# One transfer instead of two for each unit's spread weights, and two small jobs moved from VectorE to ScalarE

## What was changed

Experts are reordered on the host, in the up weights, the down weights and the selection matrix alike, so that a unit's partitions 0 to 63 belong to two experts whose rows are neighbours in the HBM tensor `by_expert`, and partitions 64 to 127 to the next two. One transfer then fills a unit's 128 partitions with 2 KB each. Before, two transfers filled 64 partitions each, in two pieces of 1 KB. The four permutation matrices `PERM` and the copy `xne` of transposed x out of PSUM are made on ScalarE. The estimates and the offsets of `plan()` change too, so all lists get another order.

```diff
-        put(("perm", g), "dve", 0.41, ("ld", "small"), ("ld", "wsm"))
+        put(("perm", g), "act", 0.49, ("ld", "small"), ("ld", "wsm"))
...
-        put(("xne", w), "dve", 0.33, ("xnt", w))
+        put(("xne", w), "act", 0.29, ("xnt", w))
...
-                put(("bc", w, u), "sp", 1.0, ("cst", w))
+                put(("bc", w, u), "sp", 1.2, ("cst", w))
...
-SWITCH = {("rows", "full"): 0.12, ("rows", "columns"): 0.05, ("full", "rows"): 0.1}
+SWITCH = {("rows", "full"): 0.12, ("rows", "columns"): 0.14, ("full", "rows"): 0.1, ("full", "columns"): 0.1, ("columns", "full"): 0.1}
...
-TOGETHER, BOTH = 0.15, 0.08
+TOGETHER, BOTH = 0.3, 0.04
...
-        by_expert = nc.dram_tensor("by_expert", [NE, WIN], f32, kind="Internal").ap()
+        by_expert = nc.dram_tensor("by_expert", [NU - 1, 2, 2, WIN], f32, kind="Internal").ap()
...
-                    sp.dma_start(by_expert, CS[:, :]).then_inc(s_cst, 16)
+                    sp.dma_start(by_expert.rearrange("u h n t -> (u h n) t"), CS[:, :]).then_inc(s_cst, 16)
...
-                    for half in range(2):
-                        e0 = 2 * UNIT_CHUNKS[u][0] + half
-                        sp.dma_start(WB[64 * half:64 * half + 64, u - 1, :].rearrange("p (n t) -> p n t", n=2),
-                                     by_expert[e0:e0 + 3:2, :].partition_broadcast(INTER)).then_inc(s_wb[u], 16)
+                    sp.dma_start(WB[:, u - 1, :], by_expert[u - 1].rearrange("h n t -> h (n t)").unsqueeze(1).to_broadcast([2, INTER, BANK])).then_inc(s_wb[u], 16)
...
+                elif kind == "perm":
+                    g, = k
+                    act.wait_ge(s_ld["wsm"], 16)
+                    act.wait_ge(s_ld["small"], 16)
+                    ins = act.activation(PERM[:, g, :, :].rearrange("p a r -> p (a r)"), SMALL[:, 0:4 * P], ACT.Copy, scale=group_sel[:, g:g + 1])
...
+                elif kind == "xne":
+                    act.wait_ge(S["xnt"], N("xnt", *k))
+                    ins = copy(XNT[:, k[0], :], single("xnt", *k)[:, 0:WIN])
...
-                        dve.wait_ge(s_wb[u], 2 * 16)
+                        dve.wait_ge(s_wb[u], 16)
...
+    placed = np.arange(NE).reshape(NU - 1, 2, 2).transpose(0, 2, 1).reshape(-1)
+    up = np.concatenate([d["L0_ffn_up_w"][placed].reshape(NE * INTER, C), d["L0_ffn_shared_up_w"]], 0).T
+    down = np.concatenate([d["L0_ffn_down_w"][placed].transpose(0, 2, 1).reshape(NE * INTER, C), d["L0_ffn_shared_down_w"].T], 0)
```

More of the change, by code:

```diff
@@ L155, in work @@
                 eng = evac_engine(w, t)
-                put(("rep", w, gp, t), "pe", 0.74 if eng == "act" else 0.63, ("low", w, t), ("perm", 2 * gp + 1), ("ld", "rows" if w == 0 else "rows1"))
+                put(("rep", w, gp, t), "pe", 0.72 if eng == "act" else 0.62, ("low", w, t), ("perm", 2 * gp + 1), ("ld", "rows" if w == 0 else "rows1"))
                 put(rows_task(w, gp, t), eng, 0.49 if eng == "act" else 0.63, ("rep", w, gp, t), ("ld", "rows" if w == 0 else "rows1"))
@@ L162, in work @@
         put(("tq", w), "pe", 2 * f32mm(P), ("xne", w), ("ld", "wsm"))
-        put(("tlg", w), "dve", 0.75, ("tkve", w), ("tq", w))
+        put(("tlg", w), "dve", 0.78, ("tkve", w), ("tq", w))
         for g in range(NG):
@@ L287 @@
 BIAS = {
[3 rows of a table removed]
[L291 to L326, removed]
@@ L327 @@
-    ('wpc', 0): -32.8, ('wr', 0): 46.1, ('wr', 1): 45.8, ('x1', 0): 99.4, ('x1', 1): 112.5, ('x1s', 0): -40.2, ('x1s', 1): -42.6, ('x512', 0): 27.1,
-    ('x512', 1): -26.4, ('xc', 0): 142.3, ('xc', 1): 6.3, ('xcT', 0): 28.9, ('xcT', 1): -197.6, ('xhe', 0): -43.2, ('xhe', 1): 110.3,
-    ('xle', 0): 74.9, ('xle', 1): 80.5, ('xne', 0): 13.3, ('xne', 1): -39.4, ('xnt', 0): -67.4, ('xnt', 1): -67.3, ('xs', 0): 172.3, ('xs', 1): 70.6,
-    ('xse', 0): -18.4, ('xse', 1): 52.8, ('yst', 0): -71.8, ('yst', 1): 27.5,
[5 rows of a table added]
@@ new lines @@
+    ('dn', 1, 4): -85.0, ('et', 0): 52.6, ('et', 1): -23.7, ('exp', 0): 72.5, ('exp', 0, 0): 26.6, ('exp', 0, 1): -93.3, ('exp', 0, 2): 44.9,
+    ('exp', 0, 3): -27.1, ('exp', 1): -72.1, ('exp', 1, 0): 65.4, ('exp', 1, 1): -182.6, ('exp', 1, 2): -1240.2, ('exp', 1, 3): 4.7,
+    ('expa', 0): 14.2, ('expa', 0, 0): 85.5, ('expa', 0, 1): -74.6, ('expa', 0, 2): 87.4, ('expa', 0, 3): 92.0, ('expa', 1): -60.8,
+    ('expa', 1, 0): -21.8, ('expa', 1, 1): 52.0, ('expa', 1, 2): 285.6, ('expa', 1, 3): -30.3, ('experts', 0): 170.5, ('experts', 1): 202.3,
@@ new lines @@
+    ('fin', 0): -56.5, ('fin', 1): 50.0, ('ghigh', 0): 102.2, ('glow', 0): -37.3, ('groups', 0): 35.9, ('groups', 1): 25.4, ('groups2', 0): -81.1,
+    ('groups2', 1): 28.5, ('had', 0): 137.1, ('had', 0, 0): -73.9, ('had', 0, 1): -29.7, ('had', 0, 2): 39.1, ('had', 0, 3): 247.5,
+    ('had', 0, 4): -64.3, ('had', 1): 12.7, ('had', 1, 0): 68.5, ('had', 1, 1): 15.7, ('had', 1, 2): 5.6, ('had', 1, 3): -74.3, ('had', 1, 4): 183.1,
+    ('high', 0): 112.4, ('high', 1): -57.6, ('identr', 0): 19.5, ('logits', 0): -6.9, ('logits', 1): -61.1, ('low', 0): 9.1, ('low', 1): 5.8,
@@ new lines @@
+    ('mT', 0): -175.2, ('mT', 0, 0): 97.4, ('mT', 0, 1): -212.6, ('mT', 1): 246.9, ('mT', 1, 0): -192.8, ('mT', 1, 1): -64.0, ('madd', 1): 95.3,
+    ('madd', 1, 0): 55.4, ('madd', 1, 1): 155.1, ('max', 0): -272.1, ('max', 0, 0): 354.9, ('max', 0, 1): 2.4, ('max', 0, 2): 22.9,
+    ('max', 0, 3): 87.8, ('max', 1): -236.0, ('max', 1, 0): 889.1, ('max', 1, 1): -117.6, ('max', 1, 2): -40.8, ('max', 1, 3): -19.9,
+    ('mfin', 0): -52.4, ('mfin', 0, 0): -138.7, ('mfin', 0, 1): 81.0, ('mfin', 1): -48.9, ('mfin', 1, 0): 85.5, ('mfin', 1, 1): -81.4,
@@ new lines @@
+    ('oT', 0): 56.8, ('oT', 1): -58.8, ('oevac', 0): 109.8, ('oevac', 1): -12.4, ('pace', 0): 121.2, ('pace', 1): 89.1, ('pace', 2): -0.1,
+    ('pace', 3): 86.8, ('pairs', 0): -76.3, ('pairs', 1): -84.8, ('perm', 0): 50.3, ('perm', 1): -207.0, ('perm', 2): 34.1, ('perm', 3): 53.5,
+    ('pj', 0): 97.3, ('pj', 1): -552.8, ('pjT', 0): 32.5, ('pjT', 1): -45.9, ('proj', 0): -54.2, ('proj', 1): -110.9, ('pv', 0): -69.7,
+    ('pv', 0, 0): 65.7, ('pv', 0, 1): 87.7, ('pv', 1): -1457.5, ('pv', 1, 0): 120.5, ('pv', 1, 1): 101.2, ('qb', 0): -8.2, ('qb', 0, 0): 33.9,
@@ new lines @@
+    ('qb', 0, 1): -70.9, ('red', 0): 36.8, ('red', 0, 0): -95.4, ('red', 0, 1): 14.4, ('red', 0, 2): -84.8, ('red', 0, 3): 74.2, ('red', 1): -15.2,
+    ('red', 1, 0): 55.2, ('red', 1, 1): 134.9, ('red', 1, 2): 115.4, ('red', 1, 3): 116.3, ('relu', 0): -65.4, ('relu', 0, 0): -31.4,
+    ('relu', 0, 1): -81.3, ('relu', 0, 2): -6.0, ('relu', 0, 3): 220.2, ('relu', 0, 4): 111.2, ('relu', 1): 32.9, ('relu', 1, 0): 85.1,
+    ('relu', 1, 1): 12.7, ('relu', 1, 2): -165.8, ('relu', 1, 3): -32.4, ('relu', 1, 4): 174.4, ('rep', 0): -63.3, ('rep', 0, 0): 80.7,
@@ new lines @@
+    ('rep', 1): 55.9, ('rep', 1, 0): -358.3, ('rows_act', 0): -68.7, ('rows_act', 0, 0): -153.0, ('rows_act', 1): 253.1, ('rows_act', 1, 0): 94.4,
+    ('rr', 0): 39.0, ('rr', 1): 95.7, ('rr2', 0): -53.9, ('rr2', 1): -506.1, ('rstd', 0): -78.0, ('rstd', 1): -89.7, ('sch', 1): -21.0,
+    ('scl', 1): 74.7, ('sco', 0): 18.8, ('sco', 1): 202.1, ('score', 0): -102.7, ('score', 1): 116.4, ('sel', 0): 28.2, ('sh', 0): -1078.3,
+    ('sh', 1): 179.6, ('split', 0): -20.1, ('split', 0, 0): 19.5, ('split', 0, 1): -8.1, ('split', 1): -44.4, ('split', 1, 0): 68.0,
@@ new lines @@
+    ('split', 1, 1): 57.4, ('sqa', 0): -370.0, ('sqa', 0, 0): -4.1, ('sqa', 0, 1): -139.5, ('sqa', 0, 2): 53.3, ('sqa', 0, 3): -21.4,
+    ('sqa', 0, 4): 63.8, ('sqa', 1): -24.2, ('sqa', 1, 0): 109.4, ('sqa', 1, 1): 52.5, ('sqa', 1, 2): 37.6, ('sqa', 1, 3): -38.4, ('sqa', 1, 4): 89.8,
+    ('sqx', 0): 153.4, ('sqx', 1): 18.0, ('stats', 0): 219.7, ('stats', 1): -51.3, ('tailw', 0): -35.8, ('tailw', 1): -61.1, ('td', 0): 64.5,
+    ('td', 1): 46.0, ('tkv', 0): -73.0, ('tkv', 1): 27.5, ('tkve', 0): 26.9, ('tkve', 1): -54.8, ('tlg', 0): -60.3, ('tlg', 1): -31.6,
@@ new lines @@
+    ('tq', 0): 53.3, ('tq', 1): -185.9, ('up', 0): 44.7, ('up', 0, 0): -119.3, ('up', 0, 1): 166.5, ('up', 0, 2): -173.6, ('up', 0, 3): 66.9,
+    ('up', 0, 4): -42.9, ('up', 1): -6.6, ('up', 1, 0): 122.2, ('up', 1, 1): -373.0, ('up', 1, 2): -8.9, ('up', 1, 3): -62.8, ('up', 1, 4): -69.8,
+    ('var', 0): 178.5, ('var', 1): 86.6, ('vch', 0): -48.8, ('vch', 1): -19.3, ('vev', 0): 70.9, ('vev', 1): 47.3, ('vr', 0): -76.2, ('vr', 1): 50.7,
+    ('vs', 0): 67.3, ('vs', 1): 6.9, ('wb', 1): 15.2, ('wb', 1, 0): 44.1, ('wb', 1, 1): 157.5, ('wb', 1, 2): -70.6, ('wb', 1, 3): 18.4,
@@ new lines @@
+    ('wb', 1, 4): 22.8, ('whigh', 0): -67.5, ('whigh', 1): -153.5, ('whigh', 2): 151.6, ('whigh', 3): -222.6, ('whigh', 4): -119.1,
+    ('whigh', 5): -378.7, ('wlow', 0): 53.1, ('wlow', 1): -113.0, ('wlow', 2): -31.1, ('wlow', 3): 103.7, ('wlow', 4): 56.9, ('wlow', 5): -57.5,
+    ('wpc', 0): 78.9, ('wr', 0): -56.3, ('wr', 1): 80.3, ('x1', 0): -42.9, ('x1', 1): 72.8, ('x1s', 0): -109.6, ('x1s', 1): -105.6, ('x512', 0): -3.8,
```

(20 more changed lines are left out.)

## The program it belongs to

```python
x = x + attn(layernorm(x))      # x is (4, 1024, 128), 16 heads of 8
x = x + ffn(layernorm(x))
# in ffn, with combine (T, 32) the weights of the 6 experts chosen for a token:
h = relu2(einsum('th,eih->tei', x, up_w))     # 32 experts, 64 rows each
h = h * combine[:, :, None]
moe_out = einsum('tei,ehi->th', h, down_w)
out = moe_out + relu2(x @ shared_up_w.T) @ shared_down_w.T
```

## The kernel as it stood

| | before |
|---|---|
| device time, median of 3 runs | 106.16 us (105.32 to 106.2) |
| the profiled execution's own time | 105.47 us |
| its span, slowest core (core 4) | 103.7 us |
| spans of the eight cores | 100.7 to 103.7 us |
| TensorE matmul busy, core 4 | 96.3 us (93%) |
| VectorE busy, core 4 | 67.2 us (65%) |
| ScalarE busy, core 4 | 59.4 us (57%) |
| VectorE idle ahead of `had` (L1294), on the transfer into `WB` | 7.0 us in 8 waits |
| transfers into `WB` | 16 of 128 KB, median 3.9 us from issue to landing |
| mean granted TensorE clock, core 4 | 0.984 |

### One profiled run, no edit

One profiled execution on the slowest core, in us unless ns is written; L12 is line 12 of the kernel. 1 busy time (PEld: TensorE's weight loads), 2 busy tenths in 40 slices (PEclk: granted clock), 3 DMA queues, 4 the chain that ended last, 5 costly groups with the idle time before them and its releaser, 6 DMA issues.

```text
span 103.7 us, 2515 instructions; the slowest of 8 cores (100.7 to 103.7 us)
## 1 busy us (share of the span) xinstructions
PE 96.3 (93%) x930; PEld 76.0 (73%) x930; DVE 67.2 (65%) x190; ACT 59.4 (57%) x111; POOL 19.6 (19%) x48
## 2 busy tenths in 40 slices
PE   5997999999999999999999999999539999999990
PEld 2376788777876656668987656768449999989980
DVE  5529894697968898682889995441650328889301
ACT  0350657797583839735998989972010299991000
POOL 5030310102999930103000104000000110100000
PEclk9999999999999999999999999999985999999999
DMA  1898990000000000000000026669200000010001
GB/s 54 143 298 290 327 331 28 9 0 0 0 6 0 0 6 3 0 6 0 3 0 0 19 93 173 149 178 183 40 0 0 0 9 0 0 50 0 6 0 51
DMA packets 4252, 6.37 MB, mean 61 GB/s; under 512 B 624, under 2 KB 3728, under 8 KB 3984
## 3 DMA queue, kind: packets, MB, share of 16 engines
q1 hardware_dynamic: 3440, 4.37, 15.0%
q10 hardware_dynamic: 800, 1.84, 6.3%
HBM read 5.91 MB, written 0.29 MB: 60 GB/s over the span
## 4 chain that ended last, share of the span: by engine, by line
PE 69%; DMA 12%; SPq 10%; DVE 2%; issue 2%; ACT 1%; DVEq 0%
PE ring L1075 13%; PE sums_ps L1092 10%; SPq L653 9%; DMA SMALL<-in_small 6%; DMA WB<-by_expert 5%; PE sums_ps L903 5%; PE ring L879 4%; PE ring L976 4%; PE ring L894 3%; PE sums_ps L935 3%; PE ring L1082 2%; PE ring L889 2%; PE ring L874 2%; PE ring L989 2%; PE ring L979 2%
## 5 line engine op out<-in xcount | busy, mean ns | idle before, releaser
L1239 DVE TENSOR_REDUCE MXR<-ring 128x2 f32<-128x256 f32 (+3 forms) x32 | 24.6, 816 | 3.9 <-PE ring L879 3.9
L793 ACT ACTIVATE PT<-ring 128x768 f32<-128x768 f32 (+1 forms) x24 | 20.4, 881 | 3.2 <-PE ring L894 3.1
L1092 PE MATMUL sums_ps<-WDN,HID 128*128 128x128 f32 x128 | 16.9, 286 | 0.0
L1092 PEld LDWEIGHTS sums_ps<-WDN,HID 128*128 128x128 f32 x128 | 15.9, 200 | 0.8 <-issue 0.8
L835 ACT ACTIVATE HID<-ring 128x512 f32<-128x512 f32 x18 | 10.4, 595 | 2.5 <-PE ring L1075 2.1
L903 PE MATMUL sums_ps<-PT,VA 128*32 128x256 f32 (+1 forms) x192 | 11.1, 350 | 0.0
L1075 PE MATMUL ring<-XH,WUH 128*128 128x256 f32 x36 | 10.9, 301 | 0.0
L839 ACT ACTIVATE HID<-HID 128x512 f32<-128x512 f32 x18 | 10.5, 623 | 0.1
L1075 PE MATMUL ring<-XL,WUH 128*128 128x256 f32 x36 | 10.1, 280 | 0.0
L1294 DVE TENSOR_TENSOR HID<-HID,WB 128x512 f32<-128x512 f32 x8 | 5.5, 692 | 7.0 <-DMA WB<-by_expert 7.0
L1075 PE MATMUL ring<-XH,WUL 128*128 128x256 f32 x36 | 10.0, 279 | 0.0
(11 more groups left out here) (157 smaller groups left out, 176.3 us busy)
## 6 DMA issues: line engine op xcount, KB each, us to landing
WB<-by_expert SPq DMA_DIRECT2D x16, 128.0 KB, 3.9
HID<-in_up SPq DMA_DIRECT2D x1, 1152.0 KB, 13.4
WDN<-in_down ACTq DMA_DIRECT2D x1, 1152.0 KB, 13.3
X<-in_x SPq DMA_DIRECT2D x1, 256.0 KB, 6.5
out<-X1S SPq DMA_DIRECT2D x2, 128.0 KB, 1.7
ROWS<-in_rows ACTq DMA_DIRECT2D x1, 224.0 KB, 6.0
WSM<-in_wsm ACTq DMA_DIRECT2D x1, 194.0 KB, 6.0
SMALL<-in_small SPq DMA_DIRECT2D x1, 136.0 KB, 5.7
```

The source lines that it names most:

```text
L793: ins = act.activation(PT[:, m % NPT, 2 * (j % 2):2 * (j % 2) + 2, 0:cols], pair("exp", *k)[:, :, 0:cols], ACT.Exp, scale=SCALE)
L1092: ins = pe.matmul(dsum[:, WIN * w + P * i:WIN * w + P * i + P], HID[:, w, u, WIN * n + P * i:WIN * n + P * i + P], WDN[:, j, :], start=(u ...
L1239: ins = dve.reduce_max(MXR[:, i, pair_heads(j)], pair("max", *k)[:, :, at:at + cols], AX.X)
```

## Expected

The prediction took TensorE, busy 93% of the span, as the bound except where it starves. It summed 2.5 us from the late wait and 0.7 us from the prologue to 3.2 us, forecasting 103.0 us, range 101.0 to 105.2 us.

## Timing with the edit

Slower: a run takes 33.3% more time than it did.

The change makes the kernel a third slower: a median of 142.47 us (141.17 to 146.5) against 106.14 us (105.32 to 106.2), four executions each, a ratio of 1.333 with a 95% interval of 1.322 to 1.344.

The account below looks back on a forecast made before the run.

Parts of the forecast that it names:

- eight issues of the same price, about 0.65 us each, [...] and with its 5.3 us to land: SyncE's spreading transfers: last issued near 64.7 instead of 69.3 us, landing near 70 us, 4.6 us sooner.
- The rival named for the slower side: Reordered lists put ScalarE's new work ahead of what TensorE needs; stall and lower clock give 107.4 us; slower by over 1%: 0.08.
- the wait: TensorE's late starvation behind the spreading transfers, until 76.7 us, leaves the path; 2.5 us counted of 4.3 us.
- the 2.8 us: TensorE's idle time around the late wait for the weights, before four microseconds at clock 0.63 costing another 1.5 us.
- 0.7 us from the prologue: VectorE, without the first permutation matrix, applies the norm TensorE awaits up to 1.1 us sooner; 0.7 us counted.

## Looking back

### Why the prediction was wrong

The prediction said 103.0 us, 3.2 us faster than before. Measured were 142.47 us against 106.14 us.

**The cause of the loss.** The new transfer is written as 2 groups (two neighbouring experts' rows each) of 64 copies, so its outermost dimension is 2, and 2 of the 16 DMA engines carry it. The DMA share during the spread was 0.13, or 2 in 16, at 49 GB/s, and the spread took 46.1 us from the first issue to the last product instead of 15.1 us. Four runs fix it. With only this transfer put into the kernel before, it took 138.97 us against 105.11 us. With the new lists kept and the two old transfers put back, it took 108.29 us. With 4 groups instead of 2 the share was 0.26 to 0.27 and the rate 97 to 102 GB/s. With 64 groups (the rows of two experts laid on alternate partitions, so that the copies come outermost) the same bytes, pieces and number of transfers ran at 320 GB/s, and the changed kernel took 107.21 us.

No piece is slow by itself. A 2-KB packet takes 84 ns (median) with 2, with 4 and with 64 groups; what changes is how many are under way at once: 2, 4, and 15.7 on average. 2 KB in 84 ns are 24.4 GB/s, and the measured 49 GB/s over 2 and 98 GB/s over 4 are some 24.5 GB/s an engine. The three shapes change the number of groups and the copies in a group together (2 of 64, 4 of 32, 64 of 2), so no run parts these two.

The Trainium skill, page "DMA: Bandwidth & Descriptors", section "Why a DMA increments its semaphore by 16 and not by 1", states that the number of engines is the largest one up to 16 that divides the slowest dimension, leaving out dimensions of size 1, of both sides of the transfer. By that rule 2 and 128 give 2 engines, 4 and 128 give 4, 64 and 128 give 16. The traces agree: the DMA share was 0.13, 0.26 to 0.27, and 0.88 to 0.97.

**The step that failed: "eight issues of the same price, about 0.65 us each, [...] and with its 5.3 us to land".** The prediction took both prices from the old transfer, whose 64 copies are outermost, and carried them over to one with another shape. Measured were up to 7.4 us an issue and 19.5 us to land. The diff had what was needed, the literal `[2, INTER, BANK]` where the old code broadcast over 64 partitions first. The rival named for the slower side, a stall from ScalarE's work that would give 107.4 us, looked at the wrong part of the change, and the range up to 105.2 us had no room for the cause. By its own rows the issue was also summed a step too late: eight issues from 59.5 us at 0.65 us put the start of the last at 64.0 us, not 64.7, which is 5.2 and not 4.6 us sooner than 69.3 us. That changes nothing in the forecast, which counted 2.5 us.

**Right, at full rate: the wait was worth 2.5 us.** The prediction counted 2.5 of 4.3 us for the idle time and the low clock near 73 to 80 us. Of these, 1.5 us were taken for the low clock over all four microseconds from 76 us on, although 0.7 us of them are idle time that the 2.8 us hold already. The kernel before with the 64-group transfer gained 2.2 us (ratio 0.979, 0.969 to 0.988), its last product moved from 74.6 to 71.2 us, and both the idle time and the low clock were gone. The mechanism was right for a transfer at full rate; in the kernel as it was changed it never came into play.

**Wrong in size: 0.7 us from the prologue.** The prediction counted 0.7 of a possible 1.1 us for VectorE's earlier start, with ScalarE's new work allowed for. VectorE did apply the norm sooner without the permutation matrix ahead of it, at 7.26 instead of 8.22 us. But the four matrices hold ScalarE from 7.92 us to about 10.4 us, and its copy of the first sums (`XST`), which TensorE needs next, starts at 10.38 us, where it started at 10.28 us before. ScalarE's timeline (start us, length us), the first two lines from after, the last from before:

```profile
7.92 2.56 ACT L757 ACTIVATE PERM<-SMALL,WSM 128x512 fp32r<-128x512 bf16 x4 [1.51 <-DMA SMALL<-in_small]
10.38 0.57 ACT L743 ACTIVATE XST<-ring 128x512 f32<-128x512 f32 x1
...
10.28 0.60 ACT L746 ACTIVATE XST<-ring 128x512 f32<-128x512 f32 x1 [3.73 <-PE ring L956]
```

TensorE's product with `XST` starts at 11.06 us, against 10.98 us before. The term is zero on these two cores. The matrices cost 0.64 us each on ScalarE (2.56 over 4) and 0.48 us on VectorE.

**Left out: the new lists have idle time of their own.** From 20 to 30 us TensorE is busy for 8.6 us after the change and 9.9 us before, from 35 to 40 us for 4.0 against 5.0 us. These are the slowest cores, the first two lines from after, the last two from before; in the first stretch all eight cores of after have 8.62 to 8.66 us and all eight of before 9.83 to 9.92 us.

```profile
20.00:30.00 10.00, 8.62 (x98) 6.60 (x96) 8.79 (x18) 6.19 (x14) 5.46 (x12) 1.00 0.00 2
35.00:40.00 5.00, 4.04 (x73) 2.51 (x71) 1.83 (x4) 3.69 (x5) 1.26 (x3) 1.00 0.02 3
...
20.00:30.00 10.00, 9.92 (x99) 7.63 (x97) 8.22 (x20) 7.80 (x16) 4.41 (x12) 1.00 0.01 2
35.00:40.00 5.00, 5.00 (x72) 3.01 (x68) 4.39 (x7) 3.04 (x5) 2.00 (x5) 1.00 0.01 3
```

On single cores a spell at a lower clock follows. In the profiles of the four kernels with the new lists (the changed one, and those with 4 groups, with 64 groups and with the old transfers) 8 of 32 cores are granted 0.50 to 0.89 from 30 to 40 us; in the three with the old lists, none of 24. With the new lists and the old transfers every one of four executions has a core with a mean clock of 0.936 to 0.952 and the median is 3.2 us above the kernel before; with the new lists and 64 groups it is so in six of ten, and the median is 2.1 us above. The 20 executions of the kernel before beside all these runs have no core under 0.967. So the spell comes with the new lists. What it costs is less sure: the difference of 3.2 us has no interval, and without the six executions the ratio is 0.991 with the new lists and 0.979 with the old ones, on different chips and with intervals that overlap. Which of the lists' constants or moves makes the idle time wasn't tried.

### What to carry to other kernels

Before you price a transfer, read the outermost dimension of both of its access patterns: fewer and larger pieces are worth nothing if a leading 2 leaves 14 of 16 DMA engines idle. In a profile the sign is a steady DMA share of a few sixteenths (here 0.13 at 49 GB/s) beside issues that take many times their usual length. When a layout can be chosen on the host, put the copies outermost and alternate the sources; on the old lists that turned 33.9 us of loss into 2.2 us of gain. A list made new for a small change can bring idle time far from it, so look at the clock of every core and not at the slowest alone. And price a changed instruction by its new shape, not by the row of the old one.

### What the runs showed of the hardware that was not expected

- The queue of SyncE is held up by slow transfers at their issue. With 2 engines at work the first seven issues took 0.6, 0.5, 3.3, 3.9, 7.4, 5.2 and 5.2 us, so the length of an issue tells of the transfers ahead of it.
- The same 32-KB store of the weights, one instruction with nothing heavy beside it on its own core, lands in 1.5 us on all eight cores of the kernel before. After the change it takes 1.5 us on six cores and 3.3 and 3.5 us on two, with the new lists and the old transfers 2.8 and 3.1 us on two, with four groups 4.5 and 5.3 us on the two cores that issue it last. In the runs of the transfer alone and of 64 groups it is 1.5 us on every core. So the late landing belongs to single cores and not to a kernel as a whole. The cause is open.
- Pieces of 2 KB are worth little by themselves: a packet of 2 KB takes 84 ns (median), one of 1 KB in the kernel before 46 ns.
- At 64 groups a unit of 256 KB landed a median of 6.0 us after its issue, later than a half unit of 128 KB in the kernel before (3.9 us), and yet the spread on the old lists took 10.8 us from the first issue to the last product instead of 15.1 us: the landing of one transfer doesn't tell how soon all of them are there.
